# Choosing two experts for all tiles with wide operations, and the place of one exponential

**Profile.** One profiled execution on the slowest core, in us unless ns is written; L12 is line 12 of the kernel. 1 busy time (PEld: TensorE's weight loads), 2 busy tenths in 40 slices (PEclk: granted clock), 3 DMA queues, 4 the chain that ended last, 5 costly groups with the idle time before them and its releaser, 6 DMA issues. The chain is left out here.

```text
span 3363.1 us, 107724 instructions
## 1 busy us (share of the span) xinstructions
PE 2446.5 (73%) x42096; PEld 1818.5 (54%) x42096; DVE 2012.8 (60%) x5544; ACT 1330.3 (40%) x3183; POOL 974.7 (29%) x1241
## 2 busy tenths in 40 slices
PE   5988896348888874663666188788887259999990
PEld 2555555335555554552233165556655159999980
DVE  2377888935666653544711267777777575555547
ACT  3666675235666653441500044444443002222223
POOL 0222232114555550110000122222221016666650
PEclk8999997555555556876767599999998589999995
DMA  2457797764444436665198712222211602222218
GB/s 99 150 190 271 246 332 247 282 252 106 103 100 105 96 81 190 189 192 215 35 363 344 293 37 66 66 66 66 66 60 42 216 20 85 88 88 81 54 35 303
DMA packets 350838, 497.37 MB, mean 148 GB/s; under 512 B 120140, under 2 KB 269999, under 8 KB 345960
## 3 DMA queue, kind: packets, MB, share of 16 engines
q1 hardware_dynamic: 261896, 275.28, 25.4%
q0 software_dynamic: 67392, 176.90, 16.3%
q10 hardware_dynamic: 21408, 43.52, 3.4%
HBM read 311.69 MB, written 190.46 MB: 149 GB/s over the span
## 5 line engine op out<-in xcount | busy, mean ns | idle before, releaser
L1106 ACT ACTIVATE ss_write_ps<-ss_state,ss_gammas 128x64 f32<-128x64 f32 x1024 | 263.2, 302 | 195.9 <-DVE ss_state L1154 195.9
L2840 PE MATMUL se_up_ps<-se_xT,se_w 128*128 128x128 f32 x2176 | 266.6, 276 | 0.0
L477 PE MATMUL dc_rows_ps<-dc_weights,dc_hT 128*128 128x512 f32 x512 | 258.6, 629 | 7.8 <-ACT dc_rows L606 6.4
L2848 PE MATMUL se_y_ps<-se_w,se_aT 128*128 128x256 f32 x1088 | 257.2, 379 | 0.0
L2840 PEld LDWEIGHTS se_up_ps<-se_xT,se_w 128*128 128x128 f32 x2176 | 255.2, 193 | 0.2 <-DVE se_w L2905 0.2
L2905 DVE COPY se_w<-mx_weights 128x2048 f32 x136 | 167.9, 1236 | 144.2 <-issue 132.7
L2803 POOL DMA_INDIRECT scratch_picked<-se_y,se_give x136 | 198.4, 1459 | 68.5 <-issue 52.7
L2797 POOL DMA_INDIRECT se_xs<-scratch_h,se_take x136 | 141.7, 1042 | 258.0 <-DVE se_take L2922 244.3
L1154 DVE TENSOR_TENSOR ss_state<-ss_write_ps,ss_block_mask 128x128 f32<-128x128 f32 x512 | 129.9, 292 | 134.3 <-PE ss_write_ps L1071 134.3
L1071 PE MATMUL ss_write_ps<-ss_solved,ss_k_rows 16*64 16x64 f32 x4096 | 180.8, 322 | 37.6 <-DVE ss_solved L1149 36.7
L2848 PEld LDWEIGHTS se_y_ps<-se_w,se_aT 128*128 128x128 f32 x1088 | 196.4, 190 | 21.1
(11 more groups left out here) (388 smaller groups left out, 5538.6 us busy)
## 6 DMA issues: line engine op xcount, KB each, us to landing
scratch_rows<-dc_rows POOLq DMA_DIRECT2D x64, 512.0 KB, 6.0
scratch_vw<-dc_out POOLq DMA_DIRECT2D x64, 512.0 KB, 5.9
ex_w<-in_w_all SPq DMA_DIRECT2D x32, 1024.0 KB
dc_c_rows<-scratch_rows SPq DMA_DIRECT2D x64, 384.0 KB, 5.5
w_first<-in_w_all SPq DMA_DIRECT2D x24, 1024.0 KB, 18.8
ss_wq_rows<-scratch_vw SPq DMA_DIRECT2D x128, 128.0 KB, 2.3
scratch_picked<-wa_zeros ACTq DMA_DIRECT2D x32, 512.0 KB, 14.3
cb_y<-scratch_picked SPq DMA_DIRECT2D x32, 512.0 KB, 9.1
```

The source lines that it names most:

```text
L477: mm = pe.matmul(to, hT[i][:, k, :], weights[:, k, columns], start=(k == 0), stop=(k == HALVES - 1), skip_group_check=True)
L1106: ins = act.activation(write_ps[b][:, k, 0:WIDTH], state[b][:, k, :], ACT.Copy, scale=gammas[i][:, b, k, c:c + 1])
L2840: mm = pe.matmul(up_ps[i % 2][:, c * P:(c + 1) * P], w[i % (2 * AHEAD)][:, k * DFF + c * P:k * DFF + (c + 1) * P], xT[i % 2][:, k, :], sta ...
L2848: mm = pe.matmul(y_ps[i % 2][:, 0:DIM], aT[i % 2][:, c, :], w[i % (2 * AHEAD)][:, HALVES * DFF + c * DIM:HALVES * DFF + (c + 1) * DIM], st ...
```

**Timings so far.**

| what | value |
|---|---|
| median of 3 executions | 3362.7 us (3361.78 to 3369.03) |
| span of the profiled execution | 3363.1 us |
| TensorE busy over the span | 2446.5 us (73%) |
| VectorE busy over the span | 2012.8 us (60%) |
| ScalarE busy over the span | 1330.3 us (40%) |
| GpSimd busy over the span | 974.7 us (29%) |
| first search of `build_slots` begins | 2634.86 us |
| last operation of `build_slots` begins | 2749.74 us |

**Computes.**

```python
logits = jnp.einsum('btd,ed->bte', x, gate_w) + expert_bias
topk_logits, topk_idx = jax.lax.top_k(logits, TOP_K)          # TOP_K = 2
topk_w = jax.nn.softmax(topk_logits, axis=-1)
onehot = jax.nn.one_hot(topk_idx, E_TOT, dtype=x.dtype)       # E_TOT = 12
w = jnp.einsum('btk,btke->bte', topk_w, onehot)
w_ffn = w[..., :E_FFN]                                        # E_FFN = 8
w_zero = jnp.sum(w[..., E_FFN:], axis=-1)
...
out = jnp.einsum('bte,bted->btd', w_ffn, y) + w_zero[..., None] * x
```

**Change tried.** The 64 operations `max` and 64 `max_index` are replaced by operations over all 64 tiles: for each of the two picks a maximum over the experts, a comparison with it, the lowest number among the equal ones, and the one-hot array `hot` of that number; between the picks the first pick's logit is pushed down by a huge negative number. That is eleven operations over 64 x 12 elements per partition, and the subtraction for the gap. `numbers` is loaded first and has a semaphore of its own. ScalarE's exponential stands ahead of its 16 weight issues instead of behind them.

```diff
-                sync.dma_start(numbers[:, :], d["numbers"]).then_inc(consts, 16)
+                sync.dma_start(numbers[:, :], d["numbers"]).then_inc(numbers_in, 16)
...
             def _(act):
+                act.wait_ge(gap_ready, at(1))
+                act.activation(gap[:, 1, :], gap[:, 0, :], ACT.Exp).then_inc(gap_exp, 1)
                 for e in range(E):
                     act.dma_start(weights[:, e, 0:W1].rearrange("p (k f) -> p k f", k=HALVES), d["ffn1_w1T"][e].rearrange("(k p) f -> p k f", p=P)).then_inc(weights_in, 16)
                     act.dma_start(weights[:, e, W1:].rearrange("p (c f) -> p c f", c=FC), d["ffn1_w2T"][e].rearrange("(c p) f -> p c f", p=P)).then_inc(weights_in, 16)
-                act.wait_ge(gap_ready, at(1))
-                act.activation(gap[:, 1, :], gap[:, 0, :], ACT.Exp).then_inc(gap_exp, 1)
                 act.wait_ge(weights_in, at(16 * 2 * E))
...
             def _(vec):
-                for n in range(TILES):
-                    vec.max(best[:, n, :], logits[:, n, :]).then_inc(found, 1)
-                vec.wait_ge(found, at(TILES))
-                for n in range(TILES):
-                    vec.max_index(best_at[:, n, :], best[:, n, :], logits[:, n, :]).then_inc(found, 1)
-                vec.wait_ge(found, at(2 * TILES))
                 seq = Chain(vec, order)
-                vec.wait_ge(consts, at(96))
-                seq.tell(vec.tensor_tensor(gap[:, 0, :], best[:, :, 1], best[:, :, 0], ALU.subtract), gap_ready, 1)
-                seq.done(vec.tensor_copy(best_n[:, :, :], best_at[:, :, :]))
-                seq.wait()
+                vec.wait_ge(numbers_in, at(16))
                 for n in range(PICKS):
-                    seq.done(vec.tensor_tensor(hot[:, n, :, :], numbers[:, :].unsqueeze(1).broadcast_to([P, TILES, ALL_EXPERTS]),
-                                               spread(best_n[:, :, n], ALL_EXPERTS), ALU.is_equal))
+                    values = logits if n == 0 else without_first
+                    seq.done(vec.tensor_reduce(best[:, n, :], values[:, :, :], AX.X, ALU.max))
+                    seq.wait()
+                    if n == 1:
+                        seq.tell(vec.tensor_tensor(gap[:, 0, :], best[:, 1, :], best[:, 0, :], ALU.subtract), gap_ready, 1)
+                    seq.done(vec.tensor_tensor(at_best[:, :, :], values[:, :, :], spread(best[:, n, :], ALL_EXPERTS), ALU.is_equal))
+                    seq.wait()
+                    seq.done(vec.scalar_tensor_tensor(at_best[:, :, :], at_best[:, :, :], float(ALL_EXPERTS), numbers[:, :].unsqueeze(1).broadcast_to([P, TILES, ALL_EXPERTS]),
+                                                      ALU.mult, ALU.subtract))
+                    seq.wait()
+                    seq.done(vec.tensor_reduce(lowest[:, :], at_best[:, :, :], AX.X, ALU.max))
+                    seq.wait()
+                    seq.done(vec.tensor_tensor(hot[:, n, :, :], at_best[:, :, :], spread(lowest[:, :], ALL_EXPERTS), ALU.is_equal))
+                    seq.wait()
+                    if n == 0:
+                        seq.done(vec.scalar_tensor_tensor(without_first[:, :, :], hot[:, 0, :, :], TAKEN, logits[:, :, :], ALU.mult, ALU.add))
+                        seq.wait()
                 vec.wait_ge(gap_exp, at(1))
```

More of the change, by code:

```diff
@@ L2534, in build_slots @@
         numbers = sb("numbers", [P, ALL_EXPERTS])
-        best = sb("best", [P, TILES, 8])
-        best_at = sb("best_at", [P, TILES, 8], INT)
-        best_n = sb("best_n", [P, TILES, 8])
+        best = sb("best", [P, PICKS, TILES])
+        lowest = sb("lowest", [P, TILES])
         pair = sb("pair", [P, PICKS, TILES])
@@ L2542, in build_slots @@
         picked = hot[:, :, :, 0:E]
+        at_best, without_first = weighted[:, 0, :, :], weighted[:, 1, :, :]
         either = sb("either", [P, TILES, E])
@@ L2563, in build_slots @@
         holder_ps = ps("holder_ps", [P, SLOT_TILES])
-        consts, order, either_ready, counted, gap_ready, gap_exp, found, weights_in, base_in, hot_ready, hot_used = map(sem, (
-            "consts", "order", "either_ready", "counted", "gap_ready", "gap_exp", "found", "weights_in", "base_in", "hot_ready", "hot_used"))
-        hot_made = sem("hot_made")
+        consts, order, either_ready, counted, gap_ready, gap_exp, weights_in, base_in, hot_ready, hot_used = map(sem, (
+            "consts", "order", "either_ready", "counted", "gap_ready", "gap_exp", "weights_in", "base_in", "hot_ready", "hot_used"))
+        hot_made, numbers_in = sem("hot_made"), sem("numbers_in")
         sem.start()
@@ L2593, in _ @@
             def _(pe):
-                pe.wait_ge(consts, at(96))
+                pe.wait_ge(consts, at(80))
                 pe.wait_ge(either_ready, at(1))
@@ L2641, in _ @@
                 seq.tell(vec.tensor_tensor(either[:, :, :], picked[:, 0, :, :], picked[:, 1, :, :], ALU.add), either_ready, 1)
+                vec.wait_ge(consts, at(80))
                 vec.wait_ge(counted, at(1))
```

**Predicted.** VectorE alone was taken to set the changed stretch's pace: 30.8 us give way to 13.5 us (wait 2.4, operations 10.9 and 0.2), saving 17.3 us. So 3362.7 - 17.3 = 3345.4 us, 8 times in 10 between 3340 and 3352.

**Outcome.** Run time went down by 0.61%.

The changed kernel took 3347.15 us (median of 4 executions, 3339.05 to 3349.88), the kernel before 3365.86 us on the same chip (median of 4, 3361.78 to 3371.54). The ratio is 0.9939 with a 95% interval of 0.9925 to 0.9954: faster, by 15 to 25 us. The profiled execution has a span of 3347.3 us, against 3363.1 us before.

What follows compares the result with a forecast made beforehand.

Steps and rivals of the forecast that it cites:

- The path: From the first search to the weighting of the picks: these 30.83 us lie on the path to slot lists and experts.
- The pace: Where the change acts, from the searches to the weighting: VectorE alone sets the pace.
- The chain of twelve operations: VectorE's replacement for the searches: eleven wide operations at 0.99 us take 10.9 us, the small subtraction 0.2 us more.
- The wait for `numbers`: At the start of the changed stage: VectorE waits an estimated 2.4 us, as a 128 KB load lands 2.3 us after issue.
- The exponential: On ScalarE: 1.28 us table load and 0.30 us until VectorE goes on, starting behind the eighth operation, hidden behind the last four.
- The weights: ScalarE's weight issues move about 11 us later, off the path; some 45 us of slack remain before the weights are copied.
- What lies behind: All work later than the changed stretch should shift unchanged.
- The danger named: In the experts: TensorE's clock staying lower for some 50 us more work loses 25 us, time about 3370 us; slower 0.02.
- The table load: On ScalarE, for the exponential: 1.28 us, starting with it behind the eighth operation and hidden behind the last four.

**Why the prediction was right.**

The main cause of the gain is the place of the exponential. In the kernel before, ScalarE issued 16 loads of weights ahead of it, which kept its queue for 29.30 us, and VectorE, done with its searches and the one-hot arrays after 16.35 us, stood idle for 14.53 us until the exponential came. With the exponential alone moved ahead of the issues, the wait vanished and the kernel took 3351.66 us against 3364.54 us (ratio 0.9963); with the wide operations alone, and the exponential behind the issues, it took 3363.67 us (ratio 0.9997), and VectorE waited 15.34 us. So the wide operations are worth nothing that the time shows while the exponential is late, and 3.5 us in the timeline once it isn't: the weighting starts 16.26 us after the stage's first issue with the exponential moved alone and 12.72 us after it with both.

- The path. The prediction said that the 30.83 us from the first search to the weighting lay on the path to the slot lists and the experts. They did: a start of the weighting that came 18.22 us sooner brought the end of the slot lists 17.48 us closer to the stage's first issue, and the whole kernel became 15 to 25 us faster.
- The pace. The prediction opened with VectorE alone setting the pace of this stretch. That does not hold: with VectorE's part alone made shorter, the weighting began only 1.8 us sooner, and that because the 16 issues ahead of the exponential ended 1.85 us sooner; so ScalarE's queue set its start. The sum did not suffer, as it took the wait for the exponential away together with the searches. It put both parts of the change into one figure and did not say which of them carries it; that comes from the two runs with one part each.
- The chain of twelve operations. It was put at 11.1 us, with 0.99 us for each of the eleven wide ones; it took 11.03 us, from 2637.96 to 2648.99 us, with a new wide operation each 0.99 us. All the forms used, maximum, comparison and fused multiply and subtract, cost the same 0.95 to 0.96 us at 768 elements, so the row of an addition of that width priced them well.
- The wait for `numbers`. It was put at 2.4 us from the landing of a larger load, and measured 1.63 us. This is the term that was mis-sized, by 0.8 us, and it makes nearly all of the difference between the 13.5 us forecast for the new start and the 12.66 us measured. It isn't a fixed number either: beside the weights' issues, in the kernel with the wide operations alone, it was 2.77 us.
- The exponential. It was to be ready before VectorE needs it, with 1.28 us of table load (ScalarE's table for the function) behind the gap. It ended at 2645.41 us, 3.58 us ahead of its use; the table load didn't stand behind the gap at all, but ran at 2636.34 us, ahead of the wait.
- The weights. Their issues were to move by about 11 us without any cost. They moved by 8.82 us from the first issue (10.34 us on the timeline), and the transfers ended near 2688 us. To the end of the slot lists that leaves 46 us of slack, where some 45 us were forecast, and to the first copy of the weights, at 2743.64 us, 55 us. In the kernel with the exponential moved alone they moved by 14.2 us and nothing waited for them either.
- What lies behind. It was said to shift unchanged. Nearly so: 0.74 us came back between the weighting and the slot lists. The last section has the reason; when the changed kernel was profiled again it was 0.15 us, so it is no fixed price.
- The danger named. TensorE's clock could have stayed at the lower level deeper into the experts and cost 25 us. It did not: the work from the experts' first copy of `take_row` to the end took 605.11 us, against 605.24 us before.

The forecast of 3345.4 us and the measured 3347.15 us differ by less than the executions scatter, and the forecast gain of 17.3 us lies inside the interval. That they come so close is in part luck. The weighting began 0.9 us sooner than forecast, mostly by the landing of `numbers`, and 0.9 us that the forecast left out were lost behind it (0.74 us up to the slot lists and 0.29 us from there to the experts' first copy, less 0.13 us in the rest), so the two errors cancel in the profiles. The table load, which ran in another place than argued, had no weight in the sum.

**What to carry to other kernels.**

In this kernel 16 issues held ScalarE's queue for 27 to 29 us, and the exponential behind them had to wait: a small operation that another engine waits for belongs ahead of a run of issues in the same queue, if the transfers have slack. Before shortening a chain of work, look at the idle time in front of its consumer: while a wait for something else ends later, a shorter chain only makes that wait longer, and the order in which two improvements are made decides which of them seems to bring anything. Price a changed piece from the first issue of its stage, not from the span's start, as the stage's own start drifted by up to 6.4 us between the profiled executions (2630.21 to 2636.62 us).

**What the runs showed of the hardware.**

In the kernel before, the first issues on ScalarE's queue took 0.4 to 0.6 us each, the later ones up to 4.5 us (4.47 us for the one at 2659.60 us), while the transfers moved some 355 GB/s. The Trainium skill, "DMA: Bandwidth & Descriptors", "Issuing engines are not separate DMA queues", says that issuing from several engines saves only the sequencer's issue time, "which is usually small relative to the DMA itself". In this case it was not small: the 16 issues held ScalarE's queue for 29.30 us, a time in which 355 GB/s move some 10 MB of the 16 MB that both queues asked for, and the exponential could not begin before the last of them was out. In the middle of the run a pair of issues, 1 MB, came every 5.0 us (2641.94, 2646.98 and 2651.98 us with the wide operations alone), a time in which 355 GB/s move 1.8 MB for both queues. Issues that wait for the transfers ahead of them would fit this, but what makes the later issues long was not tried.

Where the exponential stands first in ScalarE's part of the stage, its table load ran ahead of the wait for the gap and cost nothing: at 2636.34 us in the kernel after, over 7.5 us before the exponential began. Behind the issues it ran only after the last of them (2664.11 us in the kernel before). It took 1.28 us, and the exponential behind it began 0.02 us later when it had nothing to wait for (2657.66 + 1.28 and 2658.96 us with the wide operations alone). The Trainium skill, "ScalarE: Activation LUTs", "What ACT_TABLE_LOAD costs", has about 1283 ns for the load, which the trace confirms, and 1380 ns for a drain that belongs to every switch to a different set. No such time shows here between load and exponential, nor ahead of the load, which began 0.03 us behind the last issue (2653.16 + 4.47 and 2657.66 us in the same kernel).

The 0.74 us given back come nearly all from TensorE. Near the end of the stage VectorE makes the one-hot arrays `line_hot` in 8 pieces, and TensorE adds each into the slot lists with a group of 32 matmuls. In the kernel after, VectorE waited twice for these matmuls before it could write the next piece; the timeline has the idle time in brackets:

```profile
2688.53 2.29 DVE L2710 TENSOR_TENSOR sl_line_hot<-sl_slot_tiles,sl_line 128x2048 f32<-128x2048 f32 x1 [0.46 <-PE sl_holder_ps L2601]
...
2702.11 2.29 DVE L2710 TENSOR_TENSOR sl_line_hot<-sl_slot_tiles,sl_line 128x2048 f32<-128x2048 f32 x1 [0.52 <-PE sl_holder_ps L2601]
```

Busy time by stretch in the kernel after (stretch, its length, then busy us of TensorE, its weight loads, VectorE, ScalarE and GpSimd with the number of instructions, the granted clock, DMA share, GB/s):

```profile
2675.00:2695.00 20.00, 10.61 (x64) 10.41 (x64) 19.37 (x51) 0.00 (x0) 0.00 (x0) 0.67 0.70 234
2695.00:2712.00 17.00, 14.01 (x80) 13.81 (x81) 16.20 (x40) 0.00 (x0) 0.00 (x0) 0.72 0.00 0
2712.00:2733.00 21.00, 15.52 (x114) 14.72 (x112) 18.99 (x52) 0.00 (x0) 0.00 (x0) 0.92 0.00 1
```

The two pieces ahead of these waits took 6.92 and 6.98 us from start to start, the others 6.60 us, which makes 0.7 us. None of VectorE's pieces in the kernel before had such a wait. The granted clock is given as the mean of a stretch; TensorE's two levels are 1.2 and 2.4 GHz (0.50 and 1.00). In the kernel before, the granted clock was 1.00 from 2711.6 to 2728.6 us, and a group of 32 matmuls took 3.97 us there; its first group, from 2698.2 to 2704.8 us, ran at 0.62 and took 6.38 us, just under the 6.6 us that VectorE needs for one piece. In the kernel after, the groups that VectorE waited for began at 2681.58 and 2695.09 us after idle time of TensorE (22.44 and 2.90 us), and were not done after 6.6 us; the granted clock was 0.56 from 2681.5 to 2688.5 us and from 2695.0 to 2702.1 us. So the lower level shows in VectorE's chain only where a group outlasts a piece: two waits of 0.98 us together here, one of 0.2 us when the same kernel was profiled again, and three of 1.3 us together in the kernel with the wide operations alone. Why the clock rose later in one execution than in the other wasn't tried.
